# Attention heads with paired maxima, three single score banks and ten causal units; last experts rebuilt

### What does this kernel compute?

```python
# layer 0 (16 heads of 8 features, not causal)
scores = jnp.einsum('bhtd,bhsd->bhts', q, k) * scale
attn = jax.nn.softmax(scores, axis=-1)
out = jnp.einsum('bhts,bhsd->bhtd', attn, v)
...
# layer 3 (16 heads of 8 features after rotary embedding, causal)
score = jnp.einsum('bhqd,bhkd->bhqk', Q, K) / scale
score = score - 10000000000.0 * (1.0 - causal)
weights = jax.nn.softmax(score, axis=-1)
attn = jnp.einsum('bhqk,bhkd->bhqd', weights, V)
merged = jnp.transpose(attn, (0, 2, 1, 3)).reshape(batch, seq, dim)
return (merged @ ow).astype(x.dtype)
...
# layer 3, feed-forward: the best of 8 experts for each token, 128 -> 512 -> 128
gate = jnp.max(probs, axis=-1)
idx = jnp.argmax(probs, axis=-1)
h1 = jnp.maximum(jnp.einsum('th,ehf->etf', xt, W1) + b1[:, None, :], 0.0)
ye = jnp.einsum('etf,efh->eth', h1, W2) + b2[:, None, :]
y = jnp.einsum('te,eth->th', onehot, ye) * gate[:, None]
```

### What was edited?

- `fill` issues the maxima of one query tile as pairs of blocks: the first on rows 0 to 63 of qs and ks, the second on rows 64 to 127 of two further tiles, qd and kd, which hold the same products; eight of the nine products are used. Loads per head go from 6 to 12.
- Non-causal heads have four banks of maxima, and one reduction takes two banks; causal heads keep three banks and a reduction per block.
- Scores go into a ring of three single banks, three chunks ahead of the exponential, which takes 512 columns at most. The transpose of the split maxima goes through that ring, and ScalarE copies it out.
- A causal head has ten units of four pieces: short units are put together, and the pieces that would meet in one bank go to a second bank of sums, copied out and stored in a second tensor, head_more.
- In `experts_top1` the loop over tiles is unrolled; the first layer's weights of the tile's expert are copied by VectorE and used as the stationary side, so that the hidden values come out transposed and get bias and rectifier from ScalarE (two blocks) and VectorE (two). Each tile's rows are scattered to their tokens as they come; denominators are inverted packed and the sums scaled within the loop. The heads' loads there go through GpSimd's queue, the rows' through SyncE's.

```diff
+    def piece(u, b, second=False):
+        return u, b, max(b * BLK, u * P if causal else 0), (b + 1) * BLK, second
+    runs = []
+    if causal:
+        units = [[piece(u, b) for b in range(NB)] for u in range(4)]
+        units += [[piece(u + 8, 3, True)] + [piece(u, b) for b in (1, 2, 3)] for u in range(4, 8)]
+        units += [[piece(u, 3, True), piece(u, 2, True), piece(u + 1, 2), piece(u + 1, 3)] for u in (8, 10)]
+    else:
+        units = [[piece(u, b) for b in range(NB)] for u in range(NT)]
     for i in range(NT):
         hi = (i + 1) * P if causal else T
-        runs += [(i, b, min(BLK, hi - b * BLK), causal and hi <= (b + 1) * BLK) for b in range(NB) if b * BLK < hi]
+        blocks = [(b, min(BLK, hi - b * BLK)) for b in range(NB) if b * BLK < hi]
+        for k in range(0, len(blocks), 2):
+            runs.append((i, blocks[k:k + 2], causal and k + 2 >= len(blocks)))
     return units, runs
...
 def attention_heads(nc, K, layer, causal, scatter=None):
     units, runs = causal_plan(causal)
-    NR = len(runs)
-    chunks = [(u, a, cols) for u, halves in enumerate(units) for a, cols in halves]
+    NU, ITEMS = len(units), len(runs)
+    chunks = [(u, k) + piece for u, pieces in enumerate(units) for k, piece in enumerate(pieces)]
     NC = len(chunks)
-    first_chunk = [min(n for n, c in enumerate(chunks) if c[0] == u) for u in range(NT)] + [NC]
+    first_chunk = [NB * u for u in range(NU + 2)]
     ROUND = 3
     LOOPED = (HEADS - 2) // ROUND * ROUND
-    TURN_AT = 12 if causal else 3
-    ITEMS = NR + 1
-    LEAD = TURN_AT + ITEMS // (3 if causal else 4)
+    SLACK = 2
+    LEAD = SLACK + ITEMS // 3
     EVEN = 550
-    FILLED = 3
-    load = [EVEN + sum(c1 - c0 for _, cols in units[u] for _, c0, c1 in cols) for u in range(NT)]
-    upto = [round(ITEMS * sum(load[:u]) / sum(load)) for u in range(NT + 1)]
-    items = list(range(TURN_AT)) + [None] + list(range(TURN_AT, NR))
-    first_items = [None] + list(range(NR))
+    FILLED, RING, SUMS = (3, 3, 2) if causal else (4, 3, 1)
+    HALF = 64
+    before = [sum(len(blocks) for _, blocks, _ in runs[:j]) for j in range(ITEMS + 1)]
+    BLOCKS = before[-1]
+    load = [EVEN + sum(c1 - c0 for _, _, c0, c1, _ in pieces) for pieces in units]
+    upto = [round(ITEMS * sum(load[:u]) / sum(load)) for u in range(NU + 1)]
+    TURN_UNIT = min(u for u in range(NU) if upto[u] + LEAD >= ITEMS + SLACK)
+    TURN_AT = first_chunk[TURN_UNIT + 1] + RING
+    EVENTS = NC + 1
...
+        qd = [S.sb(f"qd{i}", [P, T], BF16) for i in range(ROUND)]
+        kd = [S.sb(f"kd{i}", [P, T], BF16) for i in range(ROUND)]
         vh = [S.sb(f"vh{i}", [P, NT, VW]) for i in range(ROUND)]
-        ot = [S.sb(f"ot{i}", [P, BLK]) for i in range(ROUND)]
+        ot = [S.sb(f"ot{i}", [P, SUMS, BLK]) for i in range(ROUND)]
         probs = [S.sb(f"probs{i}", [P, T]) for i in range(2)]
...
-        pS = S.ps("pS", [P, 2, 2 * BLK])
+        pS = S.ps("pS", [P, RING, BLK])
         pM = S.ps("pM", [P, FILLED, BLK])
-        pO = S.ps("pO", [P, BLK])
+        pO = S.ps("pO", [P, SUMS, BLK])
...
+                    n = PARTS if r < PARTS - 1 else PARTS - 1
+                    rows = slice(HALF + r * PARTS * HD, HALF + (r * PARTS + n) * HD)
+                    sp.dma_start(qd[c % ROUND][rows, :], K.parts[0][h, 0:n].rearrange("a d t -> (a d) t"))\
+                      .then_inc(stacked[c % ROUND], 16)
+                    sp.dma_start(kd[c % ROUND][rows, :], K.parts[1][h, r].unsqueeze(0).broadcast_to([n, HD, T]))\
+                      .then_inc(stacked[c % ROUND], 16)
...
+            def bank_of(c, j, k):
+                return (BLOCKS * c + before[j] + k) % FILLED
+            def fill(p, c, j):
+                n = BLOCKS * (ROUND * p + c) + before[j + 1]
+                i, blocks, masked = runs[j]
+                if j == 0:
+                    pe.wait_ge(stacked[c % ROUND], 16 * LOADS * (p + c // ROUND + 1))
+                if not isinstance(n, int) or n > FILLED:
+                    pe.wait_ge(taken, n - FILLED)
+                for k, (b, w) in enumerate(blocks):
+                    rows = slice(k * HALF, (k + 1) * HALF)
+                    last = k == len(blocks) - 1
+                    mm = pe.matmul(pM[:, bank_of(c, j, k), 0:w], (qs, qd)[k][c % ROUND][rows, i * P:(i + 1) * P],
+                                   (ks, kd)[k][c % ROUND][rows, b * BLK:b * BLK + w], start=True,
+                                   stop=not (masked and last))
+                if masked:
+                    mm = pe.matmul(pM[:, bank_of(c, j, len(blocks) - 1), w - P:w], K.ident_b[:, :], K.neg_above[:, :],
+                                   start=False, stop=True)
+                mm.then_inc(filled, 1)
+            def turn(p, c, event):
+                e, slot = event
+                if not isinstance(e, int) or e >= RING:
+                    pe.wait_ge(exped, e - RING + 1)
+                pe.wait_ge(split, ROUND * p + c + 1)
+                pe.transpose(pS[:, slot, :].bitcast(BF16)[:, 0:P], max_parts[:, :, :].rearrange("p a t -> p (a t)"),
+                             K.ident_b[:, :]).then_inc(scored, 1)
             def score_chunk(p, c, n):
                 h = ROUND * p + c
-                u, _, cols = chunks[n]
+                _, _, u, _, c0, c1, _ = chunks[n]
+                e = EVENTS * h + place(p, c, n) + 1
+                slot = (EVENTS * c + place(p, c, n) + 1) % RING
                 if n == 0:
                     pe.wait_ge(rows_in, 16 * PARTS * (h + 1))
-                if not isinstance(h, int) or h > 0 or n >= 2:
-                    pe.wait_ge(exped, NC * h + n - 1)
-                for b, c0, c1 in cols:
-                    o = c0 % (2 * BLK)
-                    diag = causal and c0 == u * P
-                    mm = pe.matmul(pS[:, (NC * c + n) % 2, o:o + c1 - c0],
-                                   ks[c % ROUND][0:STK + PARTS, u * P:(u + 1) * P],
-                                   qs[c % ROUND][0:STK + PARTS, c0:c1], start=True, stop=not diag)
-                    if diag:
-                        mm = pe.matmul(pS[:, (NC * c + n) % 2, o:o + P], K.ident_b[:, :], K.neg_below[:, :],
-                                       start=False, stop=True)
+                if not isinstance(e, int) or e >= RING:
+                    pe.wait_ge(exped, e - RING + 1)
+                diag = causal and c0 == u * P
+                mm = pe.matmul(pS[:, slot, 0:c1 - c0], ks[c % ROUND][0:STK + PARTS, u * P:(u + 1) * P],
+                               qs[c % ROUND][0:STK + PARTS, c0:c1], start=True, stop=not diag)
+                if diag:
+                    mm = pe.matmul(pS[:, slot, 0:P], K.ident_b[:, :], K.neg_below[:, :], start=False, stop=True)
                 mm.then_inc(scored, 1)
...
+                for k, (t, b, c0, c1, second) in enumerate(units[u]):
+                    group = [n for n, ch in enumerate(chunks) if (ch[1], ch[6]) == (k, second)]
+                    o = c0 - b * BLK
+                    mm = pe.matmul(pO[k * 32:k * 32 + VW, int(second), o:BLK], vh[c][:, t, :],
+                                   probs[u % 2][:, k * BLK + o:(k + 1) * BLK], start=first_chunk[u] + k == group[0],
+                                   stop=first_chunk[u] + k == group[-1])
...
+                for u in range(NU):
+                    sum_unit(p, c, u)
+                    new = [(c + n // NC, n % NC) for n in range(first_chunk[u + 1] + RING, first_chunk[u + 2] + RING)]
+                    new = [(d, n) for d, n in new if exists(p, d)]
+                    todo = [(c + d, j) for d, j in ahead(u) if exists(p, c + d)]
+                    behind = [-(-(i + 1) * len(new) // (len(todo) + 1)) for i in range(len(todo))]
+                    for k in range(len(new) + 1):
+                        for (d, j), at in zip(todo, behind):
+                            if at == k:
+                                fill(p, d, j)
+                        if k < len(new):
+                            d, n = new[k]
+                            if d == c and n == TURN_AT and exists(p, c + 1):
+                                turn(p, c + 1, (EVENTS * (ROUND * p + c) + TURN_AT + 1, (EVENTS * c + TURN_AT + 1) % RING))
+                            score_chunk(p, d, n)
...
+                    slot = (EVENTS * c + place(p, c, n) + 1) % RING
+                    act.wait_ge(scored, EVENTS * h + place(p, c, n) + 2)
+                    if k == 0:
+                        act.wait_ge(used, NU * h + u + 1)
+                    act.activation(probs[u % 2][:, k * BLK + c0 - b * BLK:(k + 1) * BLK], pS[:, slot, 0:c1 - c0], ACT.Exp)\
                        .then_inc(exped, 1)
...
+                if not causal:
+                    both = pM[:, at[0]:at[0] + 2, :]
+                    dve.reduce_max(run_max[:, i, blocks[0][0] // 2:blocks[0][0] // 2 + 1], both.rearrange("p k c -> p (k c)"),
+                                   AX.X).then_inc(taken, 2)
                 else:
```

(157 more changed lines are left out.)

318 lines of the change are left out of this document (126 added, 192 removed).

### What did one profiled run look like?

How to read it: one execution, slowest core, us unless ns; L and a number is a source line. 1 busy time by engine, 2 the same in 40 slices (tenths; PEclk the granted TensorE clock), 3 DMA queues, 4 the chain that set the end, 5 groups by cost and what they waited for, 6 DMA issues and landing times. The chain is left out here.

```text
span 2432.6 us, 34115 instructions
## 1 busy us (share of the span) xinstructions
PE 1984.5 (82%) x9995; PEld 780.7 (32%) x9996; DVE 1551.5 (64%) x3108; ACT 1051.8 (43%) x1389; POOL 311.0 (13%) x459
## 2 busy tenths in 40 slices
PE   3999999999999837899848464815499999999775
PEld 2122232223232124334424144703133333333143
DVE  5988888888888266544534453138677777777125
ACT  2166666666666723222212133312145555555522
POOL 0000000000000000000052543350300000000013
PEclk8599999999999968999869777956589999999987
DMA  3000000000000044000125734914200000000021
GB/s 123 11 12 13 19 17 13 13 24 12 12 23 2 4 152 167 0 0 0 47 95 160 238 116 135 249 40 156 80 22 21 14 22 22 22 23 14 3 67 52
DMA packets 55994, 134.82 MB, mean 55 GB/s; under 512 B 14560, under 2 KB 25056, under 8 KB 51664
## 3 DMA queue, kind: packets, MB, share of 16 engines
q1 hardware_dynamic: 36688, 88.47, 11.7%
q0 software_dynamic: 19168, 44.66, 6.0%
HBM read 84.84 MB, written 47.84 MB: 55 GB/s over the span
## 5 line engine op out<-in xcount | busy, mean ns | idle before, releaser
L713 DVE TENSOR_REDUCE heads_run_max<-heads_pM 128x1 f32<-128x512 f32 (+3 forms) x1664 | 997.8, 653 | 235.5 <-PE heads_pM L621 174.5
L698 ACT ACTIVATE heads_probs<-heads_pS 128x1024 f32<-128x1024 f32 (+4 forms) x896 | 785.3, 915 | 585.9 <-PE heads_pS L638 473.9
L621 PE MATMUL heads_pM<-heads_ks,heads_qs 72*128 72x512 bf16 (+3 forms) x1664 | 601.4, 392 | 42.8 <-DMA heads_ks<-k_parts_dram 25.5
L655 PE MATMUL heads_pO<-heads_probs,heads_vh 128*32 128x512 f32 (+3 forms) x3328 | 525.8, 584 | 0.4 <-ACT heads_probs L698 0.4
L638 PE MATMUL heads_pS<-heads_qs,heads_ks 75*128 75x512 bf16 (+3 forms) x1664 | 494.8, 371 | 2.0 <-ACT heads_probs L698 0.7
L621 PEld LDWEIGHTS heads_pM<-heads_ks,heads_qs 72*128 72x128 bf16 x1664 | 145.6, 98 | 562.0 <-DVE heads_run_max L713 422.6
L584 POOL DMA_DIRECT2D k_head_out_dram<-heads_ot x128 | 66.3, 521 | 1272.9 <-DVE heads_ot L740 1219.4
L638 PEld LDWEIGHTS heads_pS<-heads_qs,heads_ks 75*128 75x128 bf16 x1664 | 156.0, 99 | 181.7 <-ACT heads_probs L698 47.4
L655 PEld LDWEIGHTS heads_pO<-heads_probs,heads_vh 128*32 128x32 f32 x3328 | 78.2, 108 | 186.5 <-issue 166.1
L1310 DVE TENSOR_TENSOR top_hidden<-top_act_gate,top_pU 128x512 f32<-128x512 f32 x68 | 46.7, 687 | 93.2 <-ACT top_act_gate L1283 93.2
L1283 ACT ACTIVATE top_act_gate<-top_pG 128x512 f32<-128x512 f32 x68 | 40.6, 597 | 143.2 <-PE top_pC L1256 135.1
(11 more groups left out here) (339 smaller groups left out, 1915.3 us busy)
## 6 DMA issues: line engine op xcount, KB each, us to landing
heads_qs<-k_parts_dram SPq DMA_DIRECT2D x96, 96.0 KB
heads_ks<-k_parts_dram SPq DMA_DIRECT2D x96, 96.0 KB
k_h_slots_dram<-experts2a_outs POOLq DMA_DIRECT2D x24, 384.0 KB, 5.7
experts2b_rows<-k_hid_slots_dram SPq DMA_DIRECT2D x24, 384.0 KB
k_hid_slots_dram<-k_zeros SPq DMA_DIRECT2D x8, 1032.0 KB, 24.3
k_parts_dram<-proj_part SPq DMA_DIRECT2D x12, 512.0 KB, 3.9
first_w<-in_L_W_dram SPq DMA_DIRECT2D x6, 1024.0 KB
experts2b_w<-in_L_W_dram SPq DMA_DIRECT2D x24, 256.0 KB, 8.5
```

The lines of the kernel that those rows point to most:

```text
L621: mm = pe.matmul(pM[:, slot, 0:w], qs[c % ROUND][0:STK, i * P:(i + 1) * P], ks[c % ROUND][0:STK, b * BLK:b * BLK + w], start=True, stop=no ...
L655: mm = pe.matmul(pO[b * 32:b * 32 + VW, c0 - b * BLK:c1 - b * BLK], vh[c][:, u, :], probs[u % 2][:, c0:c1], start=(u == 0), stop=(u == (4 ...
L698: act.activation(probs[u % 2][:, c0:c1], pS[:, (NC * c + n) % 2, o:o + c1 - c0], ACT.Exp)\
L713: dve.reduce_max(run_max[:, i, b:b + 1], pM[:, slot, 0:w], AX.X).then_inc(taken, 1)
```

### How long did it take before?

| what | value |
|---|---|
| time, median of 3 runs | 2432.95 us (2432.94 to 2433.89) |
| the profiled execution: its own time, its span | 2434.18 us, 2432.6 us |
| TensorE (PE) busy | 1984.5 us (82%) |
| VectorE (DVE) busy | 1551.5 us (64%) |
| ScalarE (ACT) busy | 1051.8 us (43%) |
| GpSimd (POOL) busy | 311.0 us (13%) |
| DMA | 134.82 MB, mean 55 GB/s |
| copies of a head's sums to SBUF (L740), start of the first and the last of 16 | layer 0: 158.7 us, 843.95 us; layer 3: 1814.41 us, 2298.0 us |
| last expert tile's result; end of the span | about 2398 us; 2432.6 us |

### What happened to the run time?

The kernel now needs 6.8% more time.

| | before | after |
|---|---|---|
| time, median | 2434.5 us (10 runs, 2429.5 to 2439.6) | 2605.4 us (10 runs, 2581.3 to 2636.4) |
| ratio to before, 95% interval | | 1.068 (1.064 to 1.073) |
| span of the profiled execution | 2432.6 us | 2606.2 us |
| mean granted clock of TensorE | 0.890 | 0.838 |
| PE, DVE, ACT busy | 1984.5, 1551.5, 1051.8 us | 2011.3, 1517.3, 1140.3 us |

The medians are over all ten runs, while the ratio leaves out the slow runs of after (2621.7 and 2636.4 us), so it is a little under 2605.4 / 2434.5.

A forecast was written before the change was run, and what follows sets the result against it. TensorE was taken to set the pace in the heads, all three engines near 2.3 us per non-causal unit after the change. 2433 - 95 (non-causal) - 80 (causal) - 35 (last experts) = 2223 us; predicted 2225 us, between 2165 and 2315.

The forecast's parts named there:

- TensorE loses some 0.43 us per unit: Non-causal heads: if a pair of maxima on disjoint row halves runs as one, TensorE needs 0.43 us less per unit.
- non-causal heads, 95 us: Non-causal heads: a unit falls from 2.83 to 2.46 us; 256 units times 0.37 us save 95 us.
- All three engines stand near 2.3 us: Non-causal unit after the change: TensorE, VectorE and ScalarE each have about 2.3 us of work, so 2.46 us is expected.
- The causal heads (80 us): Sixteen causal heads of about 32 us: fewer sums and paired maxima, less 5 us VectorE keeps of it, save 80 us.
- 4.5 us from the sums: Causal heads: ten sums in place of sixteen, 1.05 us per four-piece sum, save about 4.5 us per head.
- nearly 3 us from paired maxima: Causal heads: issuing maxima as pairs on half rows saves TensorE nearly 3 us per head.
- "starves" behind a sum: Causal heads: with three banks of maxima VectorE runs short behind a sum, so only 5 us per head is kept.
- The last experts (35 us): After the heads, 135 us: four transposes per tile fall out, most of 39 us moves into or ahead of the loop; 35 us saved.
- The way to a slower kernel that was named: Scores wait for exponentials three back, stalling TensorE: 3.1 us per non-causal unit, 69 us lost, about 2467 us; slower had chance 0.05.

### Why was the prediction wrong?

The prediction was 2225 us, between 2165 and 2315 us, and faster; the kernel took 2605.4 us against 2434.5 us.

**The main cause was not in the prediction at all.** At a head's end TensorE now begins with the next head's first sum, whose bank VectorE copies out only behind the last unit's reductions. TensorE stands 2.0 to 2.2 us there, more at the loop's turns, and its granted clock falls from 1.00 to 0.50, for 3 to 24 us in layer 0's heads. With the copy moved ahead of those reductions and nothing else changed the kernel took 2458.1 us: 147 of the 171 us lost. The waits were the smaller part: in the two stages with heads TensorE's idle time fell by 43 us, and its busy time, for the same matmuls, by 99 us; that was the clock. In the kernel before a unit's sum stood near the unit's end, one reduction stood ahead of the copy, and the copy was done 0.12 us ahead of the next head's first sum; the change put the sum first in its unit, and with it the last unit's two reductions ahead of the copy. The prediction compared the engines' work per unit and never asked what the first instruction of a head waits for: this wait and the clock behind it stand in its sum at nothing.

This seam is not the whole miss of 380 us. With the early copy the kernel is still 233 us above the forecast: fifteen non-causal heads took 13 us more than before and fifteen causal ones 20 us more, where 95 and 80 us less were forecast for sixteen, and the stretch between the two stages took 35 us more, where nothing was forecast.

**"TensorE loses some 0.43 us per unit" (non-causal heads, 95 us).** The premise held, a pair on disjoint rows runs as one. The step that failed is taking its whole length as gain: the unit measured 2.83 us after as before. A matmul behind a change between half and whole rows starts 0.32 us after the last instead of 0.22 us, and the two pairs of a unit stand alone among scores on whole rows, which gives back what the pairs save. With the maxima on whole rows again a unit still took 2.83 us. The Trainium skill, page "TensorEngine Tiling (Array Packing)", Key Properties, says that a change of tiling mode drains TensorE; the trace fits this, with 0.32 us against 0.22 us. The sum's column groups, from which the prediction argued, pay it too, on the way in (0.32 us from the last score to the sum), for eight matmuls together.

**"All three engines stand near 2.3 us."** VectorE and ScalarE do: 2.36 us of reductions and 2.10 us of exponentials per unit. They now wait for TensorE, 0.47 and 0.72 us a unit, so their gain went into idle time.

**The causal heads (80 us).** They lost 104 us. Of the 7.5 us per head that the prediction counted, 4.5 us from the sums are right: from the start of a sum to the matmul behind it, sixteen sums took 14.5 us in a head before, and ten took 10.0 us with the early copy. (The row from which it read the length of a four-piece sum has four matmuls, two pieces; the length came out all the same, 1.07 us for four short pieces.) The nearly 3 us from paired maxima were wrong: half rows cost 1.9 us a head. The rest was taken back by the clock (0.86 in the mean; with the early copy 0.99 and 34.0 us per head instead of about 39) and by waits for two of three banks. With the copy early a head fell from 34.0 to 32.9 us when each block waited for its own bank, and to 31.0 us with whole rows too, 2.2 us less than before the change. The prediction set aside 2.5 us per head for VectorE that "starves" behind a sum; that was the right place, but the one that stood still was TensorE, for 3.4 us per head with the early copy.

**The last experts (35 us).** Right in direction and nearly in size: 43.8 us. The 23 tiles took 58 us instead of 71 us, and what follows them 16 us instead of 39 us.

**The way to a slower kernel that was named,** scores waiting for exponentials three back, was not what happened: those waits are 7.9 us in all over layer 0's heads. It appeared only when, with the copy early, both pairs of maxima were put beside the sum: the fourth score then waited 0.43 us, a unit took 3.04 us instead of 2.83 us, and the time rose by 51 us.

**What stays open.** From layer 0's last copy to layer 3's first the change costs 34 us. In the causal heads' first maxima TensorE waits five times 2.7 to 7.6 us, 28 us together, where before five waits made 7 us. Part of it is the wait for two banks at once: with the early copy this stretch took 1005.8 us, and 990.2 us when each block also waited for its own bank, with half rows and with whole rows alike, against 970.5 us before. What makes the other 20 us was not tried; nor was why the loop's turns became longer, nor why the clock of the causal heads also fell between their starts. The best of these variants, with the early copy, whole rows and a wait per bank, took 2413.6 us, 189 us above the forecast.

### What carries over to other kernels?

When the order of an in-order engine is changed, look at the first instruction behind each seam (a head's end, a loop's turn) and at what must be done for it by then, not only at the busy time inside a unit. Standstills of TensorE of about 2 us cost more than twice their length here, through the granted clock: 43 us of idle time and 99 us of busy time went with them. A single pair on half rows between matmuls on whole rows gained nothing; what longer rows of pairs would gain, no run shows.

### What did the runs show of the hardware?

- Two matmuls of 512 columns on disjoint halves of the rows start together (135.53 us both), but a change between whole and half rows costs about 0.10 us each way: 0.32 us from start to start instead of 0.22 us.
- After a standstill of 2.2 us the granted clock was 0.50 for 3 to 24 us in layer 0's heads, although TensorE was busy throughout again (3.00 of 3.00 us in the stretch at 387 us); short waits of up to 0.6 us, 47 us of them in the causal heads with the early copy, left its mean at 0.99.
- One reduction of 1024 columns over two banks took 1.18 us (2.36 us for two), two of 512 columns 1.24 us (2.48 us for four): merging saved 0.06 us for 1024 columns, and nothing of the time while TensorE set the pace.
